# The first turn of a fused attention and MLP kernel: loads reordered, half the unit vectors on VectorE, table loads and weight conversion moved, chunks interleaved

## The edit

Everything is in the first turn. The loads of the quadrature nodes and weights go from ScalarE's queue to the one load queue, behind x and ahead of Wqkv. VectorE makes the constants of the features before the first QKV result instead of after the norms, and the gains of the MLP after the first norms. GpSimd makes the unit vectors of tiles 0 and 1 alone, and VectorE those of tiles 2 and 3 (Newton steps in three operations, where GpSimd has four). GpSimd's `keep` waits for the transposes. ScalarE runs an Exp on a constant straight after its Ln. The conversion of w0 goes from the first chunk to the last on ScalarE, and its subtraction on VectorE into chunks 0 and 1. TensorE interleaves scores, causal sums and state, and issues the q and k part of the next sequence's first QKV tile ahead of the last output projection. In turns with an MLP beside the attention the order of work is unchanged.

```diff
...
         def _(sp):
             sp.dma_start(x_land[:, :, :], x_v[0]).then_inc(x_loaded, 16)
+            for half in range(P // (R * M)):
+                for vec, at in ((nodes, NODE), (weights, WEIGHT)):
+                    sp.dma_start(cst[FD * half:FD * (half + 1), at:at + 1],
+                                 vec.unsqueeze(1).to_broadcast([R, M])).then_inc(vec_loaded, 16)
             sp.dma_start(wqkv_sb[:, :, :], wqkv.rearrange("(k p) n -> p k n", p=P)).then_inc(wqkv_loaded, 16)
             sp.dma_start(bqkv_sb[:, :], bqkv.partition_broadcast(P)).then_inc(bqkv_loaded, 16)
             for n, s in enumerate((s0, s1, s2)):
-                sp.dma_start(col(SRAW + n), s.partition_broadcast(P)).then_inc(gains_loaded, 16)
-            sp.dma_start(k0_u8, k0.rearrange("(k p) n -> p k n", p=P)).then_inc(gains_loaded, 16)
+                sp.dma_start(col(SRAW + n), s.partition_broadcast(P)).then_inc(scalars_loaded, 16)
+            sp.dma_start(k0_u8, k0.rearrange("(k p) n -> p k n", p=P)).then_inc(k0_loaded, 16)
             sp.wait_ge(om_cleared, 1)
             for b in range(4):
...
                 nc.gpsimd.memset(v[:, t, :, HD:3 * HD], 1.0).then_inc(consts_made, 1)
             nc.gpsimd.memset(state[:, :, :, :], 0.0).then_inc(consts_made, 1)
-            def unit_vectors(a, base):
-                steps = Steps(pool, p_step, base, P_STEPS)
-                for some, tiles in enumerate((range(TT // 2), range(TT // 2, TT))):
+            def unit_vectors(a, base, parts=2):
+                steps = Steps(pool, p_step, base, parts * P_STEPS // 2)
+                for some, tiles in enumerate((range(TT // 2), range(TT // 2, TT))[:parts]):
                     part = slice(tiles[0], tiles[-1] + 1)
                     r, s, t = rn[:, part, :], ssq[:, part, :], rn_t[:, part, :]
...
                     pool.wait_ge(y_centred, f * 2 + some + 1)
                     nc.gpsimd.tensor_tensor(y[:, part, :], y[:, part, :], scale, ALU.mult).then_inc(y_ready, 1)
-            unit_vectors(0, 0)
+            unit_vectors(0, 0, 1)
+            pool.wait_ge(unit_turned, TT)
             pool.wait_ge(w_loaded, 32)
             keep(0)
-            unit_vectors(1, P_STEPS)
+            unit_vectors(1, P_STEPS // 2)
             keep(1)
             with pool.Fori(0, B - 2) as i:
-                unit_vectors(i + 2, (i + 2) * P_STEPS)
+                unit_vectors(i + 2, i * P_STEPS + 3 * P_STEPS // 2)
                 keep(i + 2)
                 finish(i, i + 2)
...
         @block.scalar
         def _(act):
-            for half in range(P // (R * M)):
-                for vec, at in ((nodes, NODE), (weights, WEIGHT)):
-                    act.dma_start(cst[FD * half:FD * (half + 1), at:at + 1],
-                                  vec.unsqueeze(1).to_broadcast([R, M])).then_inc(vec_loaded, 16)
             def taken(n, seq):
                 act.wait_ge(ring_drained[n % RING], seq * turns(n % RING) + (n // RING + 1))
...
             def mlp_weights(some):
-                act.wait_ge(gains_ready, KT + 3)
+                act.wait_ge(gains_ready, 3)
                 act.wait_ge(k_loaded, 32)
                 for layer, k in some:
                     if layer == 0:
+                        act.wait_ge(w0_summed, k + 1)
                         ins = act.activation(w0[:, k, :], w0[:, k, :], ACT.Identity, bias=col(ZERO), scale=col(G0))
                     elif layer == 1:
...
                     act.wait_ge(ln_asked, 1)
                     act.activation(col(T2), col(T1), ACT.Ln).then_inc(ln_made, 1)
+                    act.activation(col(UNREAD), col(ZERO), ACT.Exp)
                     act.wait_ge(om_ready, 1)
                 for g, (half, w) in enumerate(GROUPS):
...
                                     "p (g c) -> p g c", g=PAIRS), ACT.Copy).then_inc(s_copied, 1)
                     if f is None:
-                        mlp_weights((((0, 0), (0, 1)) + tuple((1, k) for k in range(2)),
-                                     tuple((1, k) for k in range(2, 5)),
-                                     tuple((1, k) for k in range(5, 8)),
-                                     ((2, 0), (2, 1)))[c])
+                        mlp_weights((tuple((1, k) for k in range(3)),
+                                     tuple((1, k) for k in range(3, 6)),
+                                     ((1, 6), (1, 7), (2, 0)),
+                                     ((2, 1), (0, 0), (0, 1)))[c])
                     if f is not None and c in (0, 2):
                         hidden(6 + c // 2, f)
...
                 st.mark(ts(col(TOP), col(NODE), ARG_MAX, None, ALU.add))
                 st.mark(nc.vector.memset(col(BIAS_K), ARG_MAX))
+                st.mark(nc.vector.memset(col(ZERO), 0.0))
                 st.sync()
                 st.mark(ts(col(HI_Q), col(C2), float(np.exp(ARG_MAX)), None, ALU.mult))
                 ts(col(LO_Q), col(C2), float(np.exp(-ARG_MAX)), None, ALU.mult).then_inc(ln_asked, 1)
-                st.mark(nc.vector.memset(col(ZERO), 0.0))
             def last_constants():
                 dve.wait_ge(ln_made, 1)
...
                 st.sync()
                 ts(col(BIAS_Q), col(LN_Q), ARG_MAX, None, ALU.add).then_inc(om_ready, 1)
+            def sum_w0(k):
+                dve.wait_ge(k0_loaded, 16)
+                tt(w0[:, k, :], k0_u8[:, k, :], k0_u8[:, KT + k, :], ALU.subtract).then_inc(w0_summed, 1)
             def mlp_gains():
-                dve.wait_ge(gains_loaded, 16 * 4)
-                for k in range(KT):
-                    tt(w0[:, k, :], k0_u8[:, k, :], k0_u8[:, KT + k, :], ALU.subtract).then_inc(gains_ready, 1)
+                dve.wait_ge(scalars_loaded, 16 * 3)
                 st.mark(ts(col(SGN, 3), col(SRAW, 3), 0.0, None, ALU.is_gt))
                 st.mark(ts(col(SAB, 3), col(SRAW, 3), 0.0, None, ALU.is_lt))
...
                 ts(ssq[:, part, :], ssq[:, part, :], -0.5, None, ALU.mult).then_inc(rn_guessed, 1)
-            def turn_unit(t, a):
-                dve.wait_ge(xn_ready, a * TT + t + 1)
+            def own_unit_vectors():
+                part = slice(TT // 2, TT)
+                r, s, t = rn[:, part, :], ssq[:, part, :], rn_t[:, part, :]
+                dve.wait_ge(rn_guessed, 4)
+                for _ in range(3):
+                    st.mark(tt(t, r, r, ALU.mult))
+                    st.sync()
+                    st.mark(tt(t, t, s, ALU.mult))
+                    st.sync()
+                    st.mark(stt(r, t, 1.5, r, ALU.add, ALU.mult))
+                    st.sync()
+                for t in range(TT // 2, TT):
+                    tt(xn[:, t, :].rearrange("p (h d) -> p h d", d=HD), qk[:, t, :].rearrange("p (h d) -> p h d", d=HD),
+                       rn[:, t, :].unsqueeze(2).to_broadcast([P, 2 * HEADS, HD]), ALU.mult).then_inc(xn_made, 1)
+            def turn_unit(t, a, first=False):
+                if first and t >= TT // 2:
+                    dve.wait_ge(xn_made, t - TT // 2 + 1)
+                elif first:
+                    dve.wait_ge(xn_ready, t + 1)
+                else:
+                    dve.wait_ge(xn_ready, a * TT + t + 1 - TT // 2)
                 nc.vector.transpose(xnb[:, t, :], xn[:, t, :]).then_inc(unit_turned, 1)
             def mask(c, half, a):
...
                     norms(1, a)
                     guess_norms(0, range(0, 2), a, steps)
+                    if f is None:
+                        mlp_gains()
                     qkv(2, a)
                 if f is not None:
...
                     hidden_first(range(2, HT), f)
                 else:
-                    feature_constants()
-                    mlp_gains()
+                    own_unit_vectors()
                     last_constants()
                 if a is not None:
-                    turn_unit(0, a)
-                    turn_unit(1, a)
+                    turn_unit(0, a, f is None)
+                    turn_unit(1, a, f is None)
                 if f is not None:
                     hidden(0, f)
                 if a is not None:
-                    turn_unit(2, a)
-                    turn_unit(3, a)
+                    turn_unit(2, a, f is None)
+                    turn_unit(3, a, f is None)
                 if f is not None:
                     hidden(1, f)
...
                     if a is not None:
                         if c < TT - 1:
+                            if f is None:
+                                mask(c + 1, 0, a)
                             take_sums(c, a, steps)
-                            mask(c + 1, 0, a)
-                            mask(c + 1, 1, a)
-                            divide(c, a, steps)
+                            if f is None:
+                                divide(c, a, steps)
+                                mask(c + 1, 1, a)
+                            else:
+                                mask(c + 1, 0, a)
+                                mask(c + 1, 1, a)
+                                divide(c, a, steps)
```

(41 more changed lines are left out.)

## The computation

```python
qkv = x @ Wqkv + bqkv                       # 256 x 768; 16 heads of 16
# features of q and k, R = 2 nodes, M = 32:
xn   = t / max(norm(t), 1e-12)              # unit vector of each head
arg  = clip((xn @ omega) * sqrt(2*s) - s, -20, 20)
feat = exp(arg) / sqrt(M) * sqrt(weight)    # 64 features a head
# causal linear attention in 4 chunks of 128 tokens
out  = (qf . cumsum(kf (x) v)) / max(qf . cumsum(kf), 1e-6)
x = layernorm(x + out @ Wout + bout)
# MLP with +-1 weights given as booleans: w = where(k, 1, -1)
h = relu(s0 * concat(x, -x) @ w0) * 2       # 512 -> 1024
h = relu(s1 * h @ w1) * 2                   # 1024 -> 1024
h = s2 * h @ w2                             # 1024 -> 256
x = layernorm(x + h)
```

## The kernel as it stood

| what | before |
|---|---|
| time, median of 3 runs | 1398.98 us (1398.9 to 1399.24) |
| profiled execution: its own time / span | 1396.19 us / 1394.2 us |
| TensorE busy, share of the span | 1353.5 us, 97% |
| VectorE / ScalarE / GpSimd busy | 71% / 43% / 21% |
| first turn: end of the last QKV product to the first product with omega | 20 us to 33.35 us |
| granted TensorE clock: 20 to 24 us / 26 to 52 us / 52 to 64 us / 66 to 72 us / from 74 us | 1.00 / 0.50 / 1.00 / 0.50 / 1.00 |
| first product of the second sequence's QKV | 83.73 us |
| a bias addition of q and k of one tile on VectorE, 128x512 f32 | 0.69 us |

### Profiler output for the unedited kernel

One profiled execution on the slowest core, in us unless ns is written; L12 is line 12 of the kernel. 1 busy time (PEld: TensorE's weight loads), 2 busy tenths in 40 slices (PEclk: granted clock), 3 DMA queues, 4 the chain that ended last, 5 costly groups with the idle time before them and its releaser, 6 DMA issues.

```text
span 1394.2 us, 35685 instructions
## 1 busy us (share of the span) xinstructions
PE 1353.5 (97%) x14208; PEld 889.2 (64%) x14208; DVE 983.1 (71%) x2201; ACT 603.1 (43%) x1042; POOL 288.4 (21%) x540
## 2 busy tenths in 40 slices
PE   4899999999999999999999999999999999999987
PEld 2665757567585765757567585766757567585754
DVE  5676676777767676676777767676676777767763
ACT  1766263362615436263362615436263362615421
POOL 5021050401305022050401305022050401305010
PEclk8699999999999999999999999999999999999999
DMA  4000010010101001000010001001010010100000
GB/s 121 16 2 16 3 31 2 1 32 2 31 2 31 2 2 31 2 31 2 1 32 2 31 2 31 2 2 31 2 31 2 1 32 2 31 2 16 2 16 16
DMA packets 23481, 22.77 MB, mean 16 GB/s; under 512 B 4648, under 2 KB 22952, under 8 KB 23336
## 3 DMA queue, kind: packets, MB, share of 16 engines
q1 hardware_dynamic: 23072, 20.45, 4.8%
q10 hardware_dynamic: 264, 0.00, 0.0%
HBM read 12.06 MB, written 8.39 MB: 15 GB/s over the span
## 4 chain that ended last, share of the span: by engine, by line
PE 95%; ACT 2%; DVE 1%; POOL 1%; DMA 0%; issue 0%; ACTq 0%; SPq 0%; POOLq 0%
PE fring L959 32%; PE ring L917 12%; PE ring L1007 9%; PE fring L971 8%; PE ring L988 5%; PE o_ps L1036 5%; PE ring L1064 5%; PE fring L943 4%; PE s_ps L1054 4%; PE ring L1017 3%; PE o_ps L1041 3%; PE o_ps L943 2%; PE s_ps L943 2%; PE fring L927 1%; PE o_ps L910 1%; PE s_ps L910 0%
## 5 line engine op out<-in xcount | busy, mean ns | idle before, releaser
L959 PE MATMUL fring<-h,w 128*128 128x512 f16 x2048 | 464.8, 379 | 0.0
L959 PEld LDWEIGHTS fring<-h,w 128*128 128x128 f16 x2048 | 194.4, 98 | 225.8
L376 POOL TENSOR_TENSOR rn_t<-rn 128x64 f32<-128x64 f32 x96 | 29.0, 302 | 971.2 <-DVE ssq L681 966.2
L644 DVE SCALAR_TENSOR_TENSOR h<-fring,h 128x512 f16<-128x512 f32 x192 | 131.2, 690 | 120.9 <-ACT h L436 120.0
L436 ACT ACTIVATE h<-fring 128x512 f16<-128x512 f32 x192 | 113.9, 593 | 174.6 <-PE fring L959 154.1
L692 DVE TENSOR_TENSOR probs<-ring,causal 128x512 f32<-128x512 f32 x256 | 159.1, 683 | 25.9 <-PE ring L1007 25.8
L917 PE MATMUL ring<-wqkv_sb,xT 128*128 128x512 f32 (+1 forms) x512 | 173.8, 491 | 1.3 <-DMA wqkv_sb<-in_Wqkv 0.9
L820 DVE TENSOR_SCALAR feat<-ring,cst 128x512 f32<-128x512 f32 x128 | 97.8, 806 | 66.2 <-PE ring L988 66.2
L917 PEld LDWEIGHTS ring<-wqkv_sb,xT 128*128 128x128 f32 x512 | 94.4, 191 | 72.2 <-issue 66.3
L1007 PE MATMUL ring<-feat 64*128 64x128 f32 x2048 | 134.0, 280 | 2.5 <-ACT kf L534 2.2
L1007 PEld LDWEIGHTS ring<-feat 64*128 64x128 f32 x2048 | 121.0, 189 | 19.3 <-issue 16.3
(11 more groups left out here) (125 smaller groups left out, 1788.8 us busy)
## 6 DMA issues: line engine op xcount, KB each, us to landing
x_land<-in_x SPq DMA_DIRECT2D x16, 512.0 KB, 5.4
out<-y SPq DMA_DIRECT2D x16, 512.0 KB, 3.5
h<-in_k SPq DMA_DIRECT2D x1, 1024.0 KB, 7.1
wqkv_sb<-in_Wqkv SPq DMA_DIRECT2D x1, 768.0 KB, 6.2
h<-in_k SPq DMA_DIRECT2D x1, 512.0 KB, 8.6
bqkv_sb<-in_bqkv SPq DMA_DIRECT2D x1, 384.0 KB, 6.6
om<-in_omega SPq DMA_DIRECT2D x16, 16.0 KB, 2.4
wout_sb<-in_Wout SPq DMA_DIRECT2D x1, 256.0 KB, 2.8
```

What stands on the lines that cost most here:

```text
L644: stt(dst, bank, 0.0 if relu else X_SCALE, hi, ALU.max if relu else ALU.mult, ALU.subtract).then_inc(taken, 1)
L959: ins = mm(fring[n % F_RING][:, :], w1[:, k, m * P:(m + 1) * P], h0[:, k, part, :], start=(k + part == 0), stop=(k == HT - 1 and part == 1))
```

## Measured

Run time went down by 0.52%.

The changed kernel takes 1392.13 us (median of four executions, 1391.28 to 1393.3) against 1398.98 us: a ratio of 0.9948, 95% interval 0.9936 to 0.996, so 6.85 us less. The profiled executions took 1396.19 us before and 1391.48 us after, spans 1394.2 and 1389.8 us. One execution of 2793.74 us, twice as long as the seven others of its kernel (the chunks interleaved alone), is left out of the ratios.

What follows compares the result with a forecast made beforehand. The prediction took the loop as bound by TensorE (97% busy) and unchanged, so only the first turn could gain: 3.8 - 1.5 + 1.3 + 1.7 + 0.7 + 3.0 = 9.0 us, about 1390 us, range 1386.5 to 1395.

Steps and rivals of the forecast that it cites:

- 1.7 us of wait: First turn's chunks: one w-tile less and the earlier state sum leave under 1 us of TensorE's 2.2 us kf wait.
- 3.0 us of clock: First turn's chunks: a shorter gap should save 3 us lost to the clock at 0.50 for some 6 us.
- 3.8 us earlier at the gate: TensorE's wait for transposed unit vectors: last transpose done at 29.3 us instead of 33.1 us, 3.8 us earlier.
- 1.5 us for a later Wqkv: Start of QKV: four small loads take issue slots ahead of Wqkv, 0.52 us each; charged 1.5 us.
- the 6.5 us summed: VectorE from 22.8 to 29.3 us: Newton operations 2.1, two products at 0.7, last constants 0.3, four transposes 2.7 us.
- Exp table: ScalarE's feature chain: the 1.28 us Exp table load leaves it and all of it counts, 1.3 us gain.
- fill the second: End of first turn: q and k products fill TensorE's 1.2 us last-ctxT wait, less a later layer norm: 0.7 us gain.
- The forecast's other side: First turn: later Wqkv (3 us), VectorE and GpSimd slowing each other (2 us), half clock from new waits (7 us): 1402 us.

## Review

### Why the prediction was nearly right, and which step missed

The prediction was 1390 us in a range of 1386.5 to 1395 us, by a sum of 9.0 us of gain in the first turn. Measured were 1392.13 us, 6.85 us less than before (1398.98 us). The first turn's part in the traces is 7.38 us.

**Main cause.** The largest part is the chunk phase (from the scores of half 1 of the first chunk to the third output projection), 4.66 us less, predicted as 1.7 us of wait and 3.0 us of clock. Before, ScalarE converted four weight tiles ahead of a copy of kf; TensorE waited 2.16 us for it at 62.5 us, and from 65.6 to 72.5 us its granted clock was 0.50 (1.2 GHz), while it was full of work. After, no such wait and 1.00 (2.4 GHz) throughout. That the short wait brings the longer loss was shown twice: with the old kernel's conversions reordered alone the wait was 1.03 us and the phase was 3.38 us shorter, with the chunks interleaved alone the wait was 1.47 us and the phase 3.53 us shorter, both at an unbroken 1.00. In the first of these the wait accounts for 1.13 us; the same work behind the wait took 6.44 us instead of 9.57 us, so the clock had cost 3.13 us, near the 3.0 us of the sum; and 0.88 us was lost again, because at full clock TensorE met the copy of kf behind the next chunk's three conversions (from its scores to the state products 2.86 us instead of 1.98 us). With conversions reordered and chunks interleaved together that wait doesn't arise, and the phase is 4.66 us shorter. *TensorE: Matmul & The Clock Gate* of the Trainium skill (section "What's actually happening") describes a clock that is granted by how busy TensorE has been; the trace agrees, as the drop follows the one stretch of these chunks in which TensorE stood (2.16 us, from 62.5 us on).

**Unit vectors and loads.** Predicted 3.8 us earlier at the gate less 1.5 us for a later Wqkv, together 2.3 us. Measured: the first omega product came 2.96 us earlier. The path on VectorE, from the second norms to the last transpose, was right in form and took 7.06 us (23.07 to 30.13 us) instead of the 6.5 us summed, since one operation of the Newton steps took 0.96 us instead of 0.23 us: it ran into GpSimd's product for tiles 0 and 1, which was busy from 21.86 to 23.98 us. In a second execution the scaling just before the Newton steps, with one tensor as input, was the one hit (1.02 us instead of 0.18 us). *SBUF — State Buffer* of the Trainium skill, section "Who interferes with whom", says that a VectorE instruction with two inputs in SBUF contends with a GpSimd instruction that reads SBUF; the trace agrees in both directions, for GpSimd's small steps took 1.40 and 1.15 us beside VectorE's subtraction of w0 and 0.32 and 0.29 us without it. The prediction named the serial halves and the constants, and not this collision in the kernel before: with all unit vectors left on GpSimd and only VectorE cleared, 1.95 us of the 3.20 us between the end of QKV and the first omega product was already there (those two small steps are 1.94 us of it), and the split added 1.25 us.

The charge for Wqkv, for the four small loads issued ahead of it, was too high in size: 1.5 us, measured 0.55 us (QKV started at 8.12 instead of 7.57 us; 0.47 to 1.14 us over four traces). Only 0.24 us of it was left at the end of QKV, and that depends on when the slow products at the start of an execution end. And the term left out what the queue bought: with the small loads issued by ScalarE again, the last landed 10.06 us after its issue, the constants began on VectorE at 13.20 instead of 5.81 us, and TensorE waited 1.95 us in the middle of QKV for the bias additions behind them, against a start 0.52 us earlier. That is about 1.4 us in favour of the loads ahead of Wqkv, an estimate from these two figures; the times of the two kernels, 1393.74 and 1393.34 us, don't separate them.

**Exp table.** Predicted 1.3 us, measured 1.43 us between the first omega product and the scores. The reading was right: before, the table load of 1.28 us stood on a chain in which ScalarE was not idle from 35.5 us until the features were done, and the step from the second to the third group of omega products fell from 5.20 to 3.78 us, 1.42 us. No run moved the table load alone; in both kernels that kept it there, and changed only the chunks, the stretch stayed at 18.90 us.

**End of the turn: the step that missed.** The prediction said that the q and k products of the next sequence, issued ahead of the last output projection, "fill the second" wait, the one for the last ctxT, for 0.7 us of gain. It was a loss of 1.67 us: the products need the bank that VectorE frees in a residual addition behind the last division, so they waited 1.61 us themselves and then delayed the last projection and the layer norm. With that order alone put back, the kernel took 1390.69 us instead of 1393.34 us, and the stretch from the third projection to the next turn's transposes went from 12.72 to 11.06 us, 11.05 us as before the change. This one error of 2.4 us turns the predicted 9.0 us into 6.6 us; the others (+0.7 us for unit vectors and loads, +0.1 us for the table, 0.0 us for the chunks) give the 7.38 us. That unit vectors and loads came out near is in part luck: a path summed 0.6 us too short and a charge that was over 1 us too high at the end of QKV partly cancelled.

**The forecast's other side** (1402 us) had Wqkv landing 3 us later, VectorE and GpSimd slowing each other by 2 us, and new waits that bring half clock for 7 us. The first was 0.55 us, the second 0.7 us, the third did not happen.

### What to carry to other kernels

Before work is moved into a wait, ask who frees the buffer that it writes: here the filler needed a PSUM bank freed later in the same chain than the data that TensorE was waiting for. Price a short stall of TensorE with what the clock does afterwards, since removing 1.13 us of wait returned 3.38 us. Small operands that open a dependent chain are worth a place ahead of the bulk loads: here they cost 0.5 us there and saved a wait of 1.95 us. And when two engines share a stretch of elementwise work, look first at what else runs beside them: 1.95 of the 3.20 us came from clearing the neighbour, and only 1.25 us from the split.

### What the runs showed of the hardware

Two things had not been expected. The last of the small loads (0.2 KB each), issued on ScalarE's queue at 3.1 us while x, Wqkv and others went through SyncE's queue, landed 10.06 us later; issued on the one queue ahead of Wqkv, its consumer ran at 5.81 us. *DMA: Bandwidth & Descriptors* of the Trainium skill, section "Queues, rings and completion order", says that both queues use the same DMA engines and that the completion count is written behind every earlier write of that engine, across its queues. The 10.06 us are in line with it, but no run here separates that from other causes.

And the products at the start of an execution ran slow, for a time that differs by execution: 1061 ns for a 128x512 product and 592 ns for the same one later (634 and 379 ns for 128x256), the change coming near 11 us in one execution of the changed kernel and near 14 us in another. The granted clock column shows 1.00 in both stretches, so this is read from the durations alone. *TensorE: Matmul & The Clock Gate* of the Trainium skill, section "What's actually happening", says that the throttled state is the default one and that activity releases it; the durations agree: 128x256 products stand 1.67 to 1 here (634 to 379 ns), and the 128x256 products of the output projection 1.66 to 1 in the chunks of the kernel before (674 ns where the granted clock was 0.50, 405 ns at 1.00). That the lower level is what slows the start is inferred from this likeness, and not shown by the clock column. The slow start moved everything behind QKV by about 1.5 us between two executions of one kernel, a fifth of what the change gained.
